# Bias rows laid out over the partitions, token-major router logits, and two low halves moved to VectorE

### What does this kernel compute?

```python
# layer 0 feed-forward: attention between the 16 heads of one token, then softmax-weighted experts
z = layernorm(x); n = gamma1 * z * rsqrt(mean(z * z) + eps)
q, kv = n @ Wq + bq, (n @ Wdown + bdown) @ Wup + bup
z2 = z + mix_heads(q, kv) @ Wo + bo
# layer 2 attention: one head over the context, values with bias bv
x = x + softmax((xn @ Wq.T + bq) @ k.T) @ v + bv
# layers 2 and 3 feed-forward: experts
logits = xn @ wr                       # 12 columns (groups and members) in layer 2, 32 in layer 3
comb = route(sigmoid_or_softmax(logits))
out = sum_e comb[:, e] * (silu(xn @ Wg[e]) * (xn @ Wu[e])) @ Wd[e]
x = x + out
```

### What does the change do?

The bias rows of the head-mix stage and of the wide attention are laid out on the host as 128 equal rows and loaded as such. The product of ones and the bias row is gone; VectorE adds the query, key and value bias in place. The output bias is added to z by GpSimd in place of a product with ones on TensorE. The bias sum of the wide attention takes the loaded rows and stands earlier in VectorE's order. The router logits are made with tokens on the partitions by one product per 128 tokens, without the copy and the transposes. The last two low halves of each expert stage are made by VectorE and no longer by GpSimd.

```diff
--- before.py
+++ after.py
@@ -929,13 +929,13 @@
             timed += [(base + KT - 0.4, dict(kind="A", **f)), (base + KT + 1.9, dict(kind="C", **f)),
                       (base + KT + 7.6, dict(kind="N", **f)), (base + KT + 8.9, dict(kind="ND", **f))]
         timed += [(KT * total + 11, dict(kind="O", **f)), (KT * total + 12, dict(kind="OD", **f))]
-        timed += [(-LEAD - 0.2, dict(kind="XM")), (-LEAD, dict(kind="X"))]
+        timed.append((-KT - LEAD - 4.2, dict(kind="X")))
         assert total == 1 and G == 1 and H == 1 and biased
-        incs = {"XM": {}, "X": {}, "S": dict(qk=1, ex=1), "PV": dict(pv=1), "M": dict(mm=1, mr=1), "MF": dict(nm=1),
+        incs = {"X": {}, "S": dict(qk=1, ex=1), "PV": dict(pv=1), "M": dict(mm=1, mr=1), "MF": dict(nm=1),
                 "Q1": dict(mj=1, mf=1, qc=1), "Q1D": {}, "Q2": dict(mj=1, mf=1), "A": dict(ac=1),
                 "N": dict(mj=1, mf=1), "ND": {}, "C": {}, "O": dict(mj=1, mf=1), "OD": {}, "F": dict(mj=1, mf=1)}
         plan = Plan(timed, incs, dict(qk=0, ex=SB, pv=PB, mm=0, mr=MB, nm=0, mj=0, mf=1, qc=0, ac=0))
-        bo_mm, bo_added, ps_x = sem("bias_made"), sem("bias_added"), ps_s[SB - 1]
+        bo_added = sem("bias_added")
         ps_out = ps_s[0:QT]
 
         @block.sync
@@ -953,12 +953,6 @@
 
             def emit(op):
                 k = op["kind"]
-                if k == "XM":
-
-
-                    for q in range(QT):
-                        r = nc.tensor.matmul(ps_x[:, q * D:(q + 1) * D], g.ones[0:1, :], bo[:, :], start=True, stop=True)
-                    r.then_inc(bo_mm, 1)
                 if k in PAUSE or k == "M":
                     fill_pause(nc, g, ps_s[0], PAUSE.get(k, 2 if op.get("first") else 1))
                 if k == "S":
@@ -968,9 +962,6 @@
                         pe.wait_ge(mf, at(op["queries"], "mf"))
 
                     pe.wait_ge(ex, at(op, "ex", SB))
-                    if t == SB - 1:
-
-                        pe.wait_ge(bo_added, 1)
                     bank = ps_s[(op["count"]["qk"] - 1) % SB]
                     nc.tensor.matmul(bank[0:n, 0:N], k_a[:, t * P:t * P + n], q_a[:, op["par4"], :], start=True, stop=False)
                     nc.tensor.matmul(bank[0:n, 0:N], k_b[0:C1, t * P:t * P + n], q_b[:, op["par4"], :],
@@ -1128,8 +1119,9 @@
                         nc.vector.tensor_tensor(dst, dst, prob[0:n, m % PB, :], ALU.add).then_inc(sv, 1)
                 elif k == "X":
 
-                    dve.wait_ge(bo_mm, 1)
-                    nc.vector.tensor_tensor(xbo[:, :], ps_x[:, 0:S], g.xb[:, 0, :], ALU.add).then_inc(bo_added, 1)
+                    dve.wait_ge(w.arrived, w.all)
+                    nc.vector.tensor_tensor(xbo[:, :].rearrange("p (q d) -> p q d", d=D), g.x[:, :, :], bo[:, None, :].broadcast_to([P, NT, D]),
+                                            ALU.add).then_inc(bo_added, 1)
                 elif k == "C":
 
                     dve.wait_ge(sp_, op["s"] * POOLED + 2 * POOLED)
@@ -1163,6 +1155,7 @@
 
                     dve.wait_ge(mj, at(op, "mj"))
                     dve.wait_ge(mf, at(op, "mf", 1))
+                    dve.wait_ge(bo_added, 1)
                     for q in range(QT):
                         r = nc.vector.scalar_tensor_tensor(g.x[:, q, :], ps_out[q][:, 0:D], rec2[:, q:q + 1], xbo[:, q * D:(q + 1) * D],
                                                            ALU.mult, ALU.add)
@@ -1643,7 +1636,7 @@
         wqkv, wdT, wup, wo, bdown, brow, bo, gamma = w.tiles("wq", "wdT", "wup", "wo", "bdown", "brow", "bo", "gamma1")
         wg, we, bg, gamma2 = w.tiles("wg", "we", "bg", "gamma2")
         stats, sq = sb("stats", [P, NT, 6]), sb("sq", [P, NT, 2])
-        bdb, bias = sb("bdb", [DC, P]), sb("bias", [P, C3])
+        bdb, bias, zb = sb("bdb", [DC, P]), brow, sb("zb", [P, NT, D])
         z, zT, qkv = sb("z", [P, NT, D]), sb("zT", [P, NT, D]), sb("qkv", [P, NT, C3])
         prod, prod2 = sb("prod", [P, NT, H * H * DH]), sb("prod2", [P, NT, H * DH * H])
         top, eatt = sb("top", [P, NT, H]), sb("eatt", [P, NT, H * H])
@@ -1669,7 +1662,7 @@
         ready, folded, keys_copied, bias_copied = sem("ready"), sem("folded"), sem("keys_copied"), sem("bias_copied")
         z_done, z_turned, zT_done, qkv_mm, qkv_done, q_copied = (sem("z_done"), sem("z_turned"), sem("zT_done"), sem("qkv_mm"),
                                                                  sem("qkv_done"), sem("q_copied"))
-        next_fold, next_folded = sem("next_fold"), sem("next_folded")
+        next_fold, next_folded, zb_done = sem("next_fold"), sem("next_folded"), sem("zb_done")
         prod_pool, prod_dve, summed, topped, centred, exp_done = (sem("prod_pool"), sem("prod_dve"), sem("summed"), sem("topped"),
                                                                   sem("centred"), sem("exp_done"))
         weighed, rest_done, esum_done, einv_done, mixed, o_done = (sem("weighed"), sem("rest_done"), sem("esum_done"), sem("einv_done"),
@@ -1701,10 +1694,9 @@
         def _(pe):
             pe.wait_ge(w.arrived, w.all)
             nc.tensor.matmul(ps_q[0][:, 0:2 * D], wdT[:, :], wup[:, :], start=True, stop=True).then_inc(folded, 1)
-            nc.tensor.matmul(ps_q[1][:, 0:C3], g.ones[0:1, :], brow[:, :], start=True, stop=False)
 
             pe.wait_ge(ready, 1)
-            nc.tensor.matmul(ps_q[1][:, D:C3], bdb[:, :], wup[:, :], start=False, stop=True).then_inc(folded, 1)
+            nc.tensor.matmul(ps_q[1][:, D:C3], bdb[:, :], wup[:, :], start=True, stop=True).then_inc(folded, 1)
 
             after_stage(pe, g, stages_done)
             for t in range(NT):
@@ -1739,11 +1731,10 @@
 
                 pe.wait_ge(o_done, t + 1)
                 nc.tensor.transpose(ps_u[t][:, 0:P], o[:, t, :], g.ident[:, :]).then_inc(o_turned, 1)
-                nc.tensor.matmul(ps_y[t][:, 0:D], g.ones[0:1, :], bo[:, :], start=True, stop=False)
-                fill_pause(nc, g, ps_t[1], 1)
+                fill_pause(nc, g, ps_t[1], 2)
 
                 pe.wait_ge(oT_done, t + 1)
-                nc.tensor.matmul(ps_y[t][:, 0:D], oT[:, t, :], wo[:, :], start=False, stop=True).then_inc(o_mm, 1)
+                nc.tensor.matmul(ps_y[t][:, 0:D], oT[:, t, :], wo[:, :], start=True, stop=True).then_inc(o_mm, 1)
                 fill_pause(nc, g, ps_t[1], 1)
 
                 pe.wait_ge(z2_done, t + 1)
@@ -1846,6 +1837,9 @@
             nc.gpsimd.tensor_copy(bdb[:, :], bdown[:, 0:1].broadcast_to([DC, P])).then_inc(ready, 1)
 
             after_stage(pool, g, stages_done)
+            for t in range(NT):
+                pool.wait_ge(z_done, t + 1)
+                nc.gpsimd.tensor_tensor(zb[:, t, :], z[:, t, :], bo[:, :], ALU.add).then_inc(zb_done, 1)
             for t in range(NT):
                 pool.wait_ge(qkv_done, t + 1)
                 q = qkv[:, t, 0:D].rearrange("p (h d) -> p h d", d=DH)[:, 0:MULTIPLIED, None, :].broadcast_to([P, MULTIPLIED, H, DH])
@@ -1887,7 +1881,7 @@
 
             dve.wait_ge(w.arrived, w.all)
             dve.wait_ge(folded, 2)
-            nc.vector.tensor_copy(bias[:, :], ps_q[1][:, 0:C3]).then_inc(bias_copied, 1)
+            nc.vector.tensor_tensor(bias[:, D:C3], ps_q[1][:, D:C3], bias[:, D:C3], ALU.add).then_inc(bias_copied, 1)
 
             for t in range(NT):
                 dve.wait_ge(qkv_mm, t + 1)
@@ -1917,7 +1911,8 @@
             def add_normed(t):
 
                 dve.wait_ge(o_mm, t + 1)
-                nc.vector.tensor_tensor(z2[:, t, :], ps_y[t][:, 0:D], z[:, t, :], ALU.add).then_inc(z2_done, 1)
+                dve.wait_ge(zb_done, t + 1)
+                nc.vector.tensor_tensor(z2[:, t, :], ps_y[t][:, 0:D], zb[:, t, :], ALU.add).then_inc(z2_done, 1)
 
             def logit(t):
 
@@ -2216,6 +2211,7 @@
     REP = max(1, FE // P)
 
     EARLY, LAG, HB, AHEAD = len(beside), 4, 6, 4
+    POOLED = NC - 2
     with ExitStack() as c:
         sem, block, stages_done = (lambda n: g.sem(f"{name}_{n}")), g.block, g.stages
         sb = lambda n, s, d=F32: c.enter_context(nc.sbuf_tensor(f"{name}_{n}", s, d))
@@ -2223,7 +2219,6 @@
         w16, sel = g.experts["w16"], g.experts["sel"][0:2 * NX, 0:NC, :]
         z16 = [sb(f"z{h}", [P, S], F16) for h in range(2)]
         combT = sb("combT", [2 * NX, S], F16)
-        lT = sb("lT", [NR, S])
         scores, comb, comb16 = sb("scores", [P, NT, NR]), sb("comb", [P, NT, NX]), sb("comb16", [P, NT, 2, NX], F16)
         extra = routing.tiles(sb, w)
         sg, su, h = sb("sg", [P, 2, S]), sb("su", [P, NC, S]), sb("h", [P, AHEAD, S])
@@ -2234,11 +2229,11 @@
         ps_g, ps_u, ps_c = ([pb(f"ps_{n}{k}", [P, 512]) for k in range(2)] for n in "guc")
 
         ps_o, ps_l, ps_k = pb("ps_o", [P, 512]), pb("ps_l", [P, 512]), ps_c[1]
-        logits, out, turned, sig = sem("logits"), sem("out"), sem("turned"), sem("sig")
+        logits, out, sig = sem("logits"), sem("out"), sem("sig")
         routed, back, st = sem("routed"), sem("back"), sem("route_step")
         z_high, z_low = sem("z_high"), sem("z_low")
```

(33 more changed lines are left out.)

### What does the profiler show before the change?

How to read it: one execution, slowest core, us unless ns; L and a number is a source line. 1 busy time by engine, 2 the same in 40 slices (tenths; PEclk the granted TensorE clock), 3 DMA queues, 4 the chain that set the end, 5 groups by cost and what they waited for, 6 DMA issues and landing times. The chain is left out here.

```text
span 524.2 us, 10560 instructions; the slowest of 8 cores (518.3 to 524.2 us)
## 1 busy us (share of the span) xinstructions
PE 462.9 (88%) x4098; PEld 270.6 (52%) x4098; DVE 335.9 (64%) x745; ACT 312.6 (60%) x518; POOL 301.7 (58%) x235
## 2 busy tenths in 40 slices
PE   6789999988868999999999977797978999997686
PEld 4445555447533455555554556554655455545454
DVE  4698888429768656565654667435656888871474
ACT  4777888843523545454545445336657879896453
POOL 3899589507300987797779500122648986991034
PEclk8999999977969999999999979969989999999799
DMA  7300023032010000000000000001020002320000
GB/s 140 101 1 4 2 85 99 13 83 85 1 41 0 1 0 2 1 2 0 1 1 1 2 13 1 3 5 39 1 68 0 3 1 60 93 68 25 1 1 11
DMA packets 10365, 13.88 MB, mean 26 GB/s; under 512 B 3382, under 2 KB 5569, under 8 KB 10315
## 3 DMA queue, kind: packets, MB, share of 16 engines
q1 hardware_dynamic: 10155, 12.79, 9.2%
q10 hardware_dynamic: 160, 0.41, 0.4%
HBM read 13.07 MB, written 0.13 MB: 25 GB/s over the span
## 5 line engine op out<-in xcount | busy, mean ns | idle before, releaser
L767 DVE TENSOR_REDUCE a_mx<-a_ps_m 128x1 f32<-128x512 f32 x192 | 122.7, 685 | 28.8 <-PE a_ps_m L524 27.9
L653 ACT ACTIVATE a_prob<-a_ps_s 128x1024 f32<-128x1024 f32 (+1 forms) x112 | 105.1, 959 | 24.3 <-PE a_ps_s L481 20.6
L1492 DVE TENSOR_REDUCE a_mx<-a_ps_m 128x1 f32<-128x400 f32 (+1 forms) x128 | 69.0, 572 | 42.5 <-PE a_ps_m L1335 41.3
L1423 ACT ACTIVATE a_prob<-a_ps_s 128x1024 f32<-128x1024 f32 (+1 forms) x56 | 53.5, 961 | 47.6 <-PE a_ps_s L1312 47.3
L524 PE MATMUL a_ps_m<-a_k,a_q 128*128 128x512 f16 (+1 forms) x256 | 70.4, 338 | 1.4 <-DVE a_mx L767 1.4
L1618 POOL TENSOR_TENSOR a_sum_w<-a_sum_w,a_prob 128x1024 f32<-128x1024 f32 x29 | 68.2, 2351 | 5.6 <-ACT a_prob L1423 2.3
L481 PE MATMUL a_ps_s<-a_q,a_k 128*128 128x512 f16 (+1 forms) x208 | 63.2, 381 | 1.2 <-ACT a_q L685 0.7
L501 PE MATMUL a_ps_o<-a_prob,a_v 128*9 128x128 f32 (+1 forms) x1664 | 54.5, 273 | 0.0
L501 PEld LDWEIGHTS a_ps_o<-a_prob,a_v 128*9 128x9 f32 (+1 forms) x1664 | 40.7, 90 | 16.6 <-issue 16.2
L1324 PE MATMUL a_ps_o<-a_prob,ctx_v 128*64 128x256 f32 (+1 forms) x416 | 48.7, 383 | 0.0
L1614 POOL TENSOR_TENSOR a_sum_w<-a_prob 128x1024 f32<-128x1024 f32 x8 | 18.8, 2348 | 46.3 <-ACT a_prob L1423 46.3
(11 more groups left out here) (408 smaller groups left out, 825.2 us busy)
## 6 DMA issues: line engine op xcount, KB each, us to landing
a_raw_w<-in_f_wg SPq DMA_DIRECT2D x7, 256.0 KB, 4.6
a_raw_w<-in_f_wu SPq DMA_DIRECT2D x7, 256.0 KB, 3.0
a_raw_w<-in_f_wd SPq DMA_DIRECT2D x7, 256.0 KB, 3.0
weights<-in_f_we SPq DMA_DIRECT2D x1, 512.0 KB
weights<-in_a_wq SPq DMA_DIRECT2D x1, 512.0 KB, 4.4
weights<-in_a_wk SPq DMA_DIRECT2D x1, 512.0 KB, 6.5
weights<-in_a_wv SPq DMA_DIRECT2D x1, 512.0 KB, 7.2
weights<-in_a_wo SPq DMA_DIRECT2D x1, 512.0 KB, 9.6
```

Source lines behind the costliest of these rows:

```text
L653: nc.scalar.activation(prob[0:n, m % PB, 0:width], op["slot"][0:n, 0:width], ACT.Exp).then_inc(ex, 1)
L767: nc.vector.reduce_max(mx[:, op["par"], op["j"], op["piece"]:op["piece"] + 1], bank[:, 0:n], AX.X).then_inc(mr, 1)
L1423: nc.scalar.activation(prob[0:n, m % PB, 0:width], ps_s[m % SB][0:n, 0:width], ACT.Exp).then_inc(ex, 1)
L1492: nc.vector.reduce_max(mx[:, op["q"], op["j"], op["piece"]:op["piece"] + 1], ps_m[(op["count"]["mm"] - 1) % MB][:, 0:n], AX.X).then_inc(mr, 1)
```

### What were the times without the change?

| | |
|---|---|
| median of 3 runs | 525.95 us (524.99 to 563.81) |
| profiled execution, time | 525.95 us |
| its span on the slowest core | 524.2 us (cores 518.3 to 524.2) |
| TensorE busy | 462.9 us (88%) |
| VectorE busy | 335.9 us (64%) |
| ScalarE busy | 312.6 us (60%) |
| GpSimd busy | 301.7 us (58%) |
| granted clock, mean of each core | 0.936 to 0.960 |

### Did it help?

New time over old: 0.9928, so faster.

| | before | after |
|---|---|---|
| median | 525.93 us (524.99 to 563.81, 4 runs) | 521.38 us (520.62 to 521.51, 4 runs) |
| ratio | | 0.9928, 95% interval [0.9908, 0.9948] |
| profiled execution | 525.95 us | 521.4 us |
| its cores' spans | 518.3 to 524.2 us | 516.9 to 519.6 us |

What follows compares the result with a forecast made beforehand. No engine bounds the kernel as a whole; where the change acts, short dependent steps do. Terms 1.3 + 1.7 + 0.9 + 0.3 = 4.2 us off 525.95 give 521.7 us, range 518.5 to 524.5 us.

Steps and rivals of the forecast that it cites:

- Head mix, 1.3 us: Head-mix stage: 1.0 us from dropping the ones product ahead of z's transposes, 0.3 from dropping the small output bias products.
- GpSimd's adds "fall in idle time": Head-mix stage: the new adds on GpSimd fall in idle time there; no time was charged for them.
- the forecast kept 1.0: Head-mix stage: transposes come about 1.4 us sooner, but the next stage's weight fold waits for its load, so 1.0 us.
- The output bias off TensorE, put at 0.3: Head-mix stage: dropping the small bias products ahead of the output products gives another 0.3 us.
- Router, first expert stage, 0.7 us: First expert stage: logits product to sigmoid needs about 0.7 us instead of 1.38, saving 0.7 us.
- Router, last expert stage, 1.0 us: Last expert stage: logits product to sigmoid needs about 1.1 us instead of 2.08, saving 1.0 us.
- The choice of experts on VectorE hangs on it entirely: Both expert stages: VectorE's choice waits wholly on the router step, so 1.0 and 0.7 us are saved.
- Tail, 0.9 us in the last stage: End of last expert stage: giving two of GpSimd's six low halves to VectorE brings the last product about 0.9 us earlier.
- 0.3 in the first: End of first expert stage: only the 0.30 us that ScalarE idles ahead of the output copy can be won.
- Wide attention, 0: Wide attention: the bias sum moves from a place where nothing waited for it to another, 0 us.
- Wider bias loads, 0: The wider bias loads run beside a long stage, 0 us.
- The clock as the way to the other side: TensorE at half clock for 10 us more elsewhere adds up to 5 us, giving 526.7; over 2% slower: 0.02.

### Why the prediction's total was right and several of its steps were wrong

The forecast was 521.7 us, by a sum of 4.2; measured were 521.38, 4.55 less than before by the medians and 3.8 by the ratio. The total agrees in part by luck: the router's and the tail's share of the last stage missed, so did the single terms of the head mix, and falls of TensorE's clock, which the sum did not hold, made up for them in some stages and cost more in others. "Mean core" below is the mean of the 8 spans; a fall is a stretch in which TensorE's granted clock drops from full to 0.50 in the midst of a stage.

**Main cause.** The bias part (bias rows loaded as 128 equal rows, no products with ones in the head mix and the wide attention) carries the largest share. Put alone into the kernel before it gives 0.9965 [0.9945, 0.9985] (1.85 us), the new router alone 0.9982 [0.9965, 0.9999] (0.95), the low halves on VectorE alone 1.0 within 0.0019. On the mean core the three give 1.8, 0.5 and 0.9 us, 3.2 together, and the whole change 3.1 (520.75 to 517.62). The slowest core, which sets the time, won 4.0 (523.37 to 519.40), because the cores lie closer together after: the slowest was 2.6 us over the mean, and is 1.8 over it.

**Head mix, 1.3 us: met where the clock pattern is the same, too small on the mean core.** The step was that a 1.64 us product of a row of ones stands ahead of the transposes of z. Its removal lets them start 1.51 us sooner (3.33 to 1.82 us into the stage), and between cores whose clock falls and rises alike the stage is 1.26 us shorter (35.96 to 34.70, and 35.69 to 34.43). But that is the price at half clock. Of 24 cores in three kernels with the product in place (the one before, and it with only the new router or only the moved low halves) five kept full clock through the start of the stage; there the product took 0.91 us and the transposes started at 1.82 us with it:

```profile
109.74 0.91 PE L1704 MATMUL f_ps_q<-weights,ones 1*128 1x384 f32 x2
```

The mean core won 2.30 us, since the stage has a long form, 36.8 to 39.7 us, in which the clock falls in its second half. In those three kernels 12 of 24 cores had that form, four of the five early ones among them; in four kernels with all of the bias part none of 32.

**GpSimd's adds "fall in idle time": wrong.** GpSimd was idle there, but its two adds made two small VectorE steps take 0.41 and 0.33 us and not 0.15 and 0.16, and the copy of the transposed z waits for them. With the adds moved behind GpSimd's large products the query, key and value products start at 2.83 and not 3.26 us, and the stage takes 34.0 us and not 34.4 or 34.7. The other terms of the stage were off too. With only the product gone, cores with no later fall take 34.2 us (35.7 before): 1.5, where the forecast kept 1.0. The output bias off TensorE, put at 0.3, gave at most 0.2: cores whose transposes start at 3.33 take 35.5 to 35.8 us with that half alone (35.7 to 36.0 before). So 1.5 and 0.2 less the 0.4 that the adds cost made the 1.3, and not 1.0 and 0.3.

**The two halves of the bias part.** With only the first product gone, 3 of 8 cores take 38.3 us in the head mix and the total does not move (1.0005). With only the output bias moved to GpSimd none is long, and the total does not move either (1.0002): its slowest cores are two that meet a fall in the wide attention (24.87 us and not 21.6). The time is that of the slowest of eight cores, and in these executions each half alone left one kind of fall on some of them. That is not all of it, since the mean core lost 0.2 us with the first half, won 0.6 with the second and 1.8 with both.

What keeps the clock up in the head mix is a fill, a dummy product. With one and not two of them behind each transpose of the heads' output, in the changed kernel, five of 8 cores are back at 36.9 to 37.0 us. Why so little decides it, no run shows.

**Router, first expert stage, 0.7 us: right where TensorE has its full clock.** From the logits product to the sigmoid 0.62 us and not 1.38, and the first hidden value weighted with the routing comes 0.6 to 0.75 earlier on all cores of the changed kernel. With the new router alone it came 0.75 earlier on four cores and 0.2 on four whose clock was at half there (products of up to 0.85 us and not 0.50). With the tail the stage is 1.14 shorter (29.45 to 28.31).

**Router, last expert stage, 1.0 us: wrong.** The sigmoid does start 1.0 us sooner after the product (1.07 and not 2.08). The step that failed is "The choice of experts on VectorE hangs on it entirely": after eight small steps of the choice VectorE stops for the first SiLU. Before, that SiLU started when ScalarE had loaded its table behind the sigmoid; now the table is there 0.77 us before the gate and up products are, and the SiLU waits for them. Once their input is whole, TensorE still works off two fills at half clock (1.20 us for both), so the first gate product starts at 5.70 us (5.6 to 5.9 before) and only 0.2 us is won on the mean core (first weighted hidden value at 14.84, before at 14.86 to 15.17). The change itself had added one of these fills. Without the two the product starts at 5.03, and the first weighted hidden value comes 0.70 us sooner.

**The later fall in that stage: not in the sum.** 15 us in, after a lull of TensorE during the choice of experts, its clock falls to 0.50 on 7 of 8 cores (34.38 us against 33.09 on the eighth), where 2 of 8 had it before. Five more cores with 1.3 us are 0.8 on the mean core; with the 0.8 that the router missed and the 0.3 of the tail below they use up the 1.9 that was forecast for the stage, and it won nothing (34.21 to 34.22). What brings the fall is open. It was on 7 of 8 cores with the bias part alone and on 5 of 8 with the new router alone, but on only 3 of 8 in the changed kernel with GpSimd's adds later, and with one fill fewer in the head mix. Without the two fills of the router none of 8 has it, and the stage is 32.39 us everywhere; that is one execution.

**Tail, 0.9 us in the last stage: mis-sized, 0.6 measured; 0.3 in the first: 0.4 measured.** From the last high half to the copy of the output it takes 1.43 us and not 2.02 and 1.82. Two low halves on GpSimd were 1.3 us (0.65 each); the 0.9 leaves 0.4 for what VectorE needs at the end. That is right for its second one (0.41), but its first, beside GpSimd's last, took 0.90.

**Wide attention, 0: right for the bias sum, but 0.35 us came from elsewhere.** The step was that the bias sum moves from a place where nothing waited for it to another, and nothing in the stage moved up to its last add to x. But behind that add VectorE idles 0.35 and not 0.70 us before it starts the next stage, so at the same clock pattern the stage takes 24.9 and not 25.2 or 25.3 us. This is so on all 8 cores of every kernel that has GpSimd add the output bias of the head mix, and of none of the others, the one with the bias sum moved and the output bias left on TensorE included. It belongs to the bias part's 1.8 us; what VectorE waits for there, no run shows.

**Wider bias loads, 0: right as far as can be seen.** The first attention, beside which they are loaded, took 0.13 us more, within the 1 to 2 us by which cores differ there.

**The clock as the way to the other side.** The forecast knew it only as a loss. It acts both ways and for some cores at random: a fall is worth up to 4.1 us in the head mix (38.3 against 34.2), 3.4 in the wide attention, 1.1 in the folded and in the fourth attention, 1.0 to 1.3 in the last expert stage. The 0.5 us that the folded attention lost on the mean core are such a fall on three cores. At the same work the clock rose at different times: before, in the last expert stage, 5.5 to 5.7 us in on three cores and 9.3 to 9.4 on three others. TensorE: Matmul & The Clock Gate in the Trainium skill (section "What's actually happening") says that the chip's watch on activity runs freely and does not begin anew with a kernel, so the moment of a change differs between runs. The cores of one execution here agree with that.

### What carries over to other kernels?

Price a change on several cores, not on the slowest alone: cut each core's span by stage, and take cores with the same clock pattern for what a step is worth and the count of cores with a long form for what the clock adds. A product ahead of others costs its time at the clock of that moment: 1.64 us here at half clock, 0.91 and nothing on the path at full. Where work leaves TensorE near a lull, look at the fills around it: one too few brought five of 8 cores about 2.5 us in one stage, and two too many, queued ahead of a product that was ready at half clock, cost all eight 0.7 us in another. An earlier input is worth only as much as the next join lets through; follow it to the join. Work given to an idle engine can still slow another one.

### What did the runs show of the hardware?

Two VectorE steps on 2 columns, each with two inputs in SBUF, took 0.41 and 0.33 us beside GpSimd's adds and 0.15 and 0.16 without them; with the adds moved the whole stage went from 34.4 and 34.7 to 34.0 us on all cores. A low half (128x256, two inputs in SBUF) on VectorE took 0.41 us with GpSimd idle, 0.60 where a GpSimd low half overlapped it for 0.32 us, and 0.90 with 0.62 us of overlap. The Trainium skill, SBUF — State Buffer, section "Who interferes with whom", says that a VectorE instruction with two SBUF inputs contends with a GpSimd instruction that reads SBUF; the traces agree.

The granted clock of TensorE fell to half on some cores and not on others of one execution of one program, in the same stage: the same instructions took 34.2 us on one core and 38.3 on another.
